# The order of the groups in the last layer of a four-layer graph network: the group with six neighbour levels first

## The chip, the cores and the metric

The kernel runs on one core of one Trainium2 chip. The metric is the device time of one execution in microseconds. The profiled execution is one more execution of the same program; all positions below ("at 4085.1") are microseconds from the start of its span.

## The reference, cut to what matters

Four graph layers, each with a residual and a layer norm (all in float32, 50000 nodes, 256 features):

```python
x = _layernorm(x + L0(x, src, dst, ...))   # sum over neighbours, two dense layers, batch norm
x = _layernorm(x + L1(x, edge_index, ...)) # two attention convolutions (4 heads, then 1 head)
x = _layernorm(x + L2(x, edge_index, ...)) # one attention convolution, relu
x = _layernorm(x + L3(x, edge_index, ...)) # one attention convolution
# an attention convolution:
h = x @ W
alpha = softmax over a node's edges of leaky_relu(a_src(h)[src] + a_dst(h)[dst])
out = segment_sum(alpha * h[src], dst) + bias
```

Each of 12500 edges is there in both directions, and each node has a loop. Most nodes have one neighbour or none, a few have up to six.

## The kernel before

**Tiling.** The nodes are sorted by their number of neighbours and lie in 49 groups of 8 columns x 128 partitions. The 26 lowest groups ("iso", called i below) have no neighbours: for them a convolution is a plain matrix product. The 23 others ("con", called C) have neighbour levels: `n_levels` is 1 for groups 0 to 15, 2 for 16 to 20, 3 for group 21 and 6 for group 22. A level of a group is one gather of a row of 264 floats for each of its 8 x 128 nodes.

**Stages of the second part.** After the first layer's dense part, five values of t are worked through for each group: t = 0 is the norm of layer 0, t = 1 and 2 the two convolutions of layer 1, t = 3 layer 2, and t = 4 layer 3, the last. C4.22 is group 22 at t = 4, i3.18 is iso group 18 at t = 3. For a con group, t > 0 needs the rows (`fast_rows`, products of the stage before) of all con groups, so no C4 gather may start before the last C3 product is stored (`rows_landed`). An iso group's stages depend on that group alone, and fill the steps between con groups.

**One list of steps.** `schedule` (L56) writes the whole order down as a list of units (one group at one t, or nothing), 259 steps long. Each engine walks through this list by itself, and for step s does its part of the units of steps a fixed distance behind:

- GpSimd (L1146 to L1152): the gathers that are due at s (`gather`, L1127, 8 indirect DMAs a level), then `scatter` of unit s-5 if its t is 4 (L1138 for a con group, L1142 for an iso group, 8 indirect DMAs each). All are issued on one queue in this order.
- VectorE (L1383 to L1393): `take` of unit s-6 (L1377, L1379: product plus kept input, iso groups at t = 1, 2), `value` of unit s-2 (for a con group `gathered`: multiplies L1303 and L1306, adds L1309, residual L1339), `spread` of unit s-2 (L1350 to L1357: sums for the norm; for iso groups at t = 1, 4 it waits for `iso_copy`), `weigh` of unit s (L1233 to L1244: logits, needs the gathered rows), `shift` of unit s-3 (L1365).
- ScalarE (L1480 to L1483): `scale` of unit s-3 (L1420, L1422), then `product` of unit s-5 (copies out of PSUM: L1450, L1453, `copy_iso` L1465) interleaved with `normalise` of unit s-4 (L1439), then the exponentials of unit s (L1413).
- TensorE (L1533 to L1542): transposes (L1505) and products (L1516, L1528, L1530) of unit s-5, for t < 4 alone.
- SyncE: loads of a group's own rows (L1068) and residuals (L1084), stores.

**What limits the gathers.** There are GOT = 6 buffers for gathered levels. `gather` of job n waits for `got_used` to reach n-5 (L1124), which VectorE raises with each add of a level (L1309). `gather_steps` (L179) gives the step of each job: three steps before its unit, each further level one step earlier, and not before the step at which the buffer comes free (unit of job n-6, plus TO_SUM = 2). A unit of an iso group is ready again LAG = 4 steps after its stage before.

**The order inside a layer.** `orders[t]` lists the con groups of a layer; `due` counts how many iso units shall have run before each. It grows by `2 * share` for each group at t = 4 (share = (130 - 32 - 48) / 115 = 0.43) and by `n_levels - 1`, so that a group of many levels gets as many other steps in front for its gathers. For groups of more than one level, a step without a ready iso unit stays empty (None) rather than being left out.

Of the kernel before, what the change touches and what calls it, by code (L numbers as in the profile page):

```python
# [50 lines left out]
def has_residual(v):  # L51

    return v.t == 0 or (v.con and v.t > 1)


def schedule(CON, ISO, n_levels, FLY, LAG, OWN=4):  # L56

    orders = {t: list(range(11)) + list(range(CON - 2, 10, -1)) + [CON - 1] for t in range(4)}  # L60
    orders[4] = list(range(11)) + list(range(CON - 1, 10, -1))
    between = 8
    total = 5 * ISO
    share = (total - 4 * between - 4 * (sum(n_levels) - CON)) / (5 * CON)

    turn = [(0, b, 0) for b in range(FLY)]
    spaced = []

    def next_iso():
        n = len(spaced)  # L70
        ready = [(at, b) for b, (t, g, at) in enumerate(turn) if g < ISO and at <= n]
        if not ready:
            return None
        b = min(ready)[1]
        t, g, _ = turn[b]
        turn[b] = (t + 1, g, n + LAG) if t < 4 else (0, g + FLY, n + LAG)
        return Unit(False, t, g)

    used, due = 0, 0.0
    for t in range(5):  # L80
        for g in orders[t]:

            due += (2 if t == 4 else 0.75) * share + (n_levels[g] - 1 if t else 0)
            while used < int(due):
                v = next_iso()
                if v is None and t and n_levels[g] == 1:
                    break
                used += v is not None
                spaced.append(v)
            spaced.append(Unit(True, t, g))  # L90
        if t < 4:
            for _ in range(between):
                v = next_iso()
                used += v is not None
                spaced.append(v)
            due += between
    while used < total:
        v = next_iso()
        used += v is not None
        spaced.append(v)  # L100
    i = k = r = w = job = pair = slot = row_pair = 0
    iso_slots = {True: 0, False: 0}
    holds = [None] * OWN
    loads, kept, moved = [0] * OWN, [0] * OWN, {}
    for s, v in enumerate(spaced):
        if v is None:
            continue
        v.s, v.i, v.pair, v.slot = s, i, pair, slot
        i += 1
        if v.con:  # L110
            v.k, v.b = k, k % OWN
            v.before, holds[v.b] = holds[v.b], v
            loads[v.b] += 1
            v.loads = loads[v.b]
            k += 1
            if v.t in (0, 2, 3):
                kept[v.b] += 1
                v.kept = kept[v.b]
            if v.t > 0:
                v.w, v.job, v.levels = w, job, n_levels[v.g]  # L120
                w += 1
                job += v.levels
            if v.t < 4:
                v.row_pair = row_pair
                row_pair += 4
                slot += 4
        else:
            if v.t < 4:
                v.iso_slot = iso_slots[v.t in (0, 3)]
                iso_slots[v.t in (0, 3)] += 2  # L130
                slot += 2
        if has_residual(v):
            v.r = r
            r += 1
        if v.t == 4:

            chain = (v.con, v.b if v.con else v.g % FLY)
            moved[chain] = moved.get(chain, 0) + 128
            v.moved = moved[chain]
        if v.t < 4:  # L140
            pair += 4
    return spaced
# [80 lines left out]
def fast_path(nc, ctx, a, out, n_nodes, n_loops, flag):  # L223
# [95 lines left out]
    with whole:  # L319
# [637 lines left out]
        TO_ROWS, TO_SENT = 6, 7  # L957
        LAG = TO_TAKE - TO_SUM
        units = schedule(CON, ISO, n_levels, FLY, LAG, OWN)
        steps = len(units)  # L960
        gather_at = gather_steps(units, 3, GOT, TO_SUM)
# [2154 lines left out]
```

How the kernel before makes its waits and increments, by code:

```python
    def at_least(e, name, n):  # L287
        if n > 0:
            e.wait_ge(sem(name), n + (goes_on[name][1] if name in goes_on else 0))
# [255 lines left out]
                    def settle():  # L545
                        e.wait_ge(sem("dve"), n_done[0])
# [616 lines left out]
                    def settle():  # L1163
                        e.wait_ge(sem("dve2"), n_done[0])
# [105 lines left out]
                    def gathered_single(v):  # L1270
# [1 line left out]
                        w = weight[v.w % 2]  # L1272
                        weights(v)
                        x = res[v.r % RES]
                        at_least(e, f"res_in{v.r % RES}", 16 * (v.r // RES + 1))
                        for j in range(NB):
                            o = own[v.b][:, j, 0:C]
                            ins = stt(out=o, in0=o, scalar=w[:, j:j + 1], in1=x[:, j, :], op0=ALU.mult, op1=ALU.add)
                            if j < NB - 1:
                                go(ins)
                        done(ins, "res_used")
                        e.wait_ge(sem("res_used"), v.r + 1)
                        settle()
                        for k in range(v.levels):
                            x = got[(v.job + k) % GOT]
# [5 lines left out]
                                    go(ins)  # L1291
                            done(ins, "got_used")
                            e.wait_ge(sem("got_used"), v.job + k + 1)
                            settle()
# [495 lines left out]
                @block.sync  # L1790
# [21 lines left out]
                            n += 16  # L1812
                    e.wait_ge(sem("edges_in"), 32)
                    e.wait_ge(sem("weights_in"), n)
```

## Time and profile before

| | |
|---|---|
| time before, median of 3 runs | 4893.64 us (4892.19 to 4897.81) |
| the profiled execution's own time | 4880.14 us |
| its span, first to last instruction | 4878.4 us |
| PE / DVE / ACT / GpSimd (POOL) busy | 73% / 64% / 49% / 64% of the span |
| POOL gathers L1127 | x936 to `f_got`, 1088.9 us |
| chain that ended last, whole span | POOL 12%, DVE 9%, PE 6% |

In the page's forty slices, the last seven (from about 4025 us) have POOL at 5, 8, 8, 8, 7, 6, ... tenths, while PE falls to 1 to 5 tenths. A busy share says little by itself here: an indirect DMA is counted busy for its own 0.95 us, and 0.30 us between two of them is not counted, though the queue is then full. So for POOL one has to look at the idle time in front of each instruction and at what ended it: "issue" means that it waited for nothing.

The views read are the chain of waits, the busy time by stretches, the groups by line in a stretch, and the timelines of each engine around the start of the last layer.

### The profile page before, as it was taken

To read this page: it belongs to the slowest core of one execution; us is meant where nothing else is said; L and a number is where in the kernel's file an instruction comes from. 1 tells how busy PE (TensorE), PEld (TensorE's weight loads), DVE (VectorE), ACT (ScalarE), POOL (GpSimd) and SP (SyncE) were. 2 spreads that over 40 slices of the span, in tenths; PEclk is the share of its full clock that TensorE was granted. 3 is DMA by queue.
4 is the path that set the end of the run, shared out by engine and by line. 5 is a ranking of instruction groups with operands and counts; after the bars stand their busy time and mean duration, and the time that the engine had idled before them with its cause. 6 is when DMAs were issued, how large, how long until landed. Compare 5 with 4: busy or idle time off the path is not lost. (4 is left out here: it accounts for less than half of the span.)

```text
span 4878.4 us, 54635 instructions
## 1 busy us (share of the span) xinstructions
PE 3582.6 (73%) x18056; PEld 2969.8 (61%) x18056; DVE 3135.6 (64%) x6324; ACT 2412.7 (49%) x5027; POOL 3142.6 (64%) x2666
## 2 busy tenths in 40 slices
PE   4999999888999599677776778857757857144352
PEld 4888888777888477556655556646646645033231
DVE  5876632222323788497785677764999668837774
ACT  1333333222333477576675657555656655433443
POOL 3225775877777787387572565534688555876887
PEclk9999999999999899889888889979989978576675
DMA  3223334555543699656673798756788854564552
GB/s 120 106 104 117 108 104 125 139 135 146 153 135 131 229 317 261 181 180 182 153 202 84 209 344 243 242 170 150 257 315 255 240 137 135 201 145 108 168 144 105
DMA packets 293701, 850.96 MB, mean 174 GB/s; under 512 B 61472, under 2 KB 171206, under 8 KB 238886
## 3 DMA queue, kind: packets, MB, share of 16 engines
q1 hardware_dynamic: 158278, 550.97, 30.6%
q0 software_dynamic: 129088, 292.36, 28.0%
q10 hardware_dynamic: 6048, 4.07, 0.3%
q8 instruction: 147, 2.41, 0.2%
q14 instruction: 140, 1.15, 0.1%
HBM read 520.08 MB, written 327.12 MB: 174 GB/s over the span
## 5 line engine op out<-in xcount | busy, mean ns | idle before, releaser
L1127 POOL DMA_INDIRECT f_got<-fast_rows,f_pos x936 | 1088.9, 1163 | 577.5 <-issue 279.6
L1516 PE MATMUL f_psum<-f_WG,f_xTs 128*128 128x264 f32 x2944 | 802.6, 405 | 215.6 <-ACT f_xTs L1453 154.5
L1528 PE MATMUL f_psum<-f_WG,f_xTs 128*128 128x256 f32 x2496 | 686.2, 408 | 228.0 <-ACT f_xTs L1453 183.6
L1516 PEld LDWEIGHTS f_psum<-f_WG,f_xTs 128*128 128x128 f32 x2944 | 525.6, 199 | 355.2 <-ACT f_xTs L1453 173.4
L929 PE MATMUL f_psum<-f_xT,f_W 128*128 128x256 f32 x3136 | 725.2, 385 | 1.3 <-ACT f_xT L871 1.3
L939 PE MATMUL f_psum<-f_W,f_hid 128*128 128x256 f32 x3136 | 711.2, 380 | 8.5 <-DVE f_z L787 8.5
L1528 PEld LDWEIGHTS f_psum<-f_WG,f_xTs 128*128 128x128 f32 x2496 | 460.5, 206 | 340.3 <-ACT f_xTs L1453 197.8
L939 PEld LDWEIGHTS f_psum<-f_W,f_hid 128*128 128x128 f32 x3136 | 597.6, 191 | 90.5 <-issue 8.9
L929 PEld LDWEIGHTS f_psum<-f_xT,f_W 128*128 128x128 f32 x3136 | 592.4, 194 | 77.1 <-ACT f_xT L871 1.7
L512 POOL DMA_INDIRECT f_xg<-x,f_perm x392 | 394.0, 1005 | 348.8 <-PE f_psum L920 201.4
L1505 PE MATMUL f_psum<-f_ident,f_iso 128*128 128x128 f32 x1664 | 266.5, 299 | 440.3 <-ACT f_iso L1439 440.3
L880 ACT ACTIVATE f_hid<-f_psum,f_b_col 128x256 f32<-128x256 f32 x784 | 307.6, 475 | 561.6 <-PE f_psum L929 561.6
L787 DVE COPY f_z<-f_psum 128x512 f32<-128x512 f32 x196 | 134.1, 689 | 695.2 <-PE f_psum L939 691.5
L1439 ACT ACTIVATE f_iso<-f_iso,f_norms 128x256 f32<-128x256 f32 x1040 | 547.6, 590 | 13.9 <-DMA out<-f_iso,f_perm 13.9
L1453 ACT ACTIVATE f_xTs<-f_psum 128x512 f32<-128x512 f32 x588 | 334.3, 592 | 419.3 <-PE f_psum L1505 419.3
L1505 PEld LDWEIGHTS f_psum<-f_ident,f_iso 128*128 128x128 f32 x1664 | 217.3, 156 | 490.5 <-ACT f_iso L1439 453.1
L1439 ACT ACTIVATE f_own<-f_own,f_norms 128x256 f32<-128x256 f32 x920 | 490.2, 591 | 0.0
L1350 DVE BATCH_NORM_STATS2 f_stats<-f_iso 128x6 f32<-128x256 f32 x1040 | 351.9, 411 | 160.0 <-ACT f_iso L1465 157.9
L1142 POOL DMA_INDIRECT out<-f_iso,f_perm x208 | 289.5, 1392 | 238.9 <-ACT f_iso L1439 178.3
L1127 POOL DMA_INDIRECT f_lists_buf<-fast_rows,f_pos x184 | 218.8, 1189 | 168.3 <-DMA fast_rows<-f_row 85.2
L1505 PE MATMUL f_psum<-f_ident,f_own 128*128 128x128 f32 x1472 | 217.1, 283 | 143.6 <-ACT f_own L1439 143.6
L1350 DVE BATCH_NORM_STATS2 f_stats<-f_own 128x6 f32<-128x256 f32 x920 | 311.7, 411 | 3.9
(253 smaller groups left out, 5875.3 us busy)
## 6 DMA issues: line engine op xcount, KB each, us to landing
f_res<-fast_x SPq DMA_DIRECT2D x118, 1024.0 KB
fast_rows<-f_row SPq DMA_DIRECT2D x92, 1056.0 KB, 6.5
f_own<-fast_rows SPq DMA_DIRECT2D x92, 1056.0 KB, 9.1
fast_x<-f_own SPq DMA_DIRECT2D x69, 1024.0 KB, 5.6
fast_x<-f_xg SPq DMA_DIRECT2D x49, 1024.0 KB, 6.2
fast_h<-f_z SPq DMA_DIRECT2D x49, 1024.0 KB, 4.3
f_iso<-fast_h SPq DMA_DIRECT2D x26, 1024.0 KB, 11.4
f_own<-fast_h SPq DMA_DIRECT2D x23, 1024.0 KB, 11.7
```

What stands on the lines that cost most here:

```text
L512: landed(e.indirect_dma_start(xg[b][:, j % NB, :], None, x_in, by_index(perm[:, j:j + 1])), f"x_in{b}")
L880: ins = e.activation(hid[n % 2][:, f, :], psum[:, at:at + 2 * P], ACT.Relu, bias=b1_col[:, f:f + 1])
L929: ins = e.matmul(psum[:, at:at + 2 * P], W1[:, k, f * P:(f + 1) * P], xT[n % 3][:, k, :], start=(k == 0), stop=(k == KC - 1))
L939: ins = e.matmul(psum[:, at:at + C], hid[n % 2][:, f, j * P:(j + 1) * P], W2[:, f, :], start=(f == 0), stop=(f == FC - 1))
L1127: landed(e.indirect_dma_start(got[n % GOT][:, j, :], None, rows_dram[v.t], by_index(pos[k][:, col:col + 1])), f"got_in{n % GOT}")
L1142: landed(e.indirect_dma_start(out, by_index(perm[:, col:col + 1]), value_of(v)[:, j, :], None), f"iso_moved{v.g % FLY}")
L1350: go(e.bn_stats(st[:, j, :], own[v.b][:, j, 0:C] if v.con else value_of(v)[:, j, :]))
L1439: ins = e.activation(y, x, ACT.Identity, bias=n[:, SH, j:j + 1], scale=n[:, RS, j:j + 1])
L1453: ins = e.activation(xT[n % 3][:], bank, ACT.Copy)
L1505: ins = e.transpose(psum[:, at:at + P], x, ident[:])
L1516: e.matmul(p[:, i * 512:i * 512 + RW], xT[n % 3][:, k, i * P:(i + 1) * P], WG[v.t + 1][:, k, :], start=(k == 0), stop=False)
L1528: e.matmul(p[:, at:at + C], xT[n % 3][:, k, i * P:(i + 1) * P], w, start=(k == 0), stop=False)
```

## The change

In the last layer (t = 4) the con groups run in the order 22, 0 to 10, 21, 20, ..., 11 instead of 0 to 10, 22, 21, ..., 11. Nothing else is edited; `gather_steps`, `load_steps` and `residual_steps` work out their steps from the new list.

```diff
@@ -58,7 +58,7 @@
     orders = {t: list(range(11)) + list(range(CON - 2, 10, -1)) + [CON - 1] for t in range(4)}
-    orders[4] = list(range(11)) + list(range(CON - 1, 10, -1))
+    orders[4] = [CON - 1] + list(range(11)) + list(range(CON - 2, 10, -1))
     between = 8
     total = 5 * ISO
```

The lists that come out of `schedule` and `gather_steps`, around the start of the last layer ("-" is an empty step, [..] the gathers and scatters that POOL issues at the step, in order; k0 is the first level):

```
before                                  after
192 i0.19   [scatter i4.16 at 193]      192 i0.19   [scatter i4.16 at 193]
195 i1.18   [scatter i17]               195 i1.18   [scatter i17]
196 i1.19                               196 i1.19
197 -                                   197 -
198 i1.20   [C0]                        198 i1.20
199 i2.18                               199 i2.18
200 i2.19   [C1]                        200 i2.19   [C22 k0]
201 C4.0                                201 -       [C22 k1]
202 i2.20   [C2]                        202 i2.20   [C22 k2]
203 C4.1                                203 i3.18   [C22 k3]
204 i3.18   [C3]                        204 i3.19   [C22 k4]
205 C4.2                                205 -       [C22 k5]
206 i3.19   [C4, scatter C0]            206 i3.20
207 C4.3                                207 i4.18
208 i3.20   [C5, scatter C1]            208 C4.22
209 C4.4                                209 i4.19
210 i4.18   [C6, scatter C2]            210 C4.0    [C0, C1]
211 C4.5    [C7]                        211 i4.20   [C2]
...                                     212 C4.1    [scatter i18]
220 C4.10   [C22 k0, scatter i20]       213 i0.21   [C3, scatter C22]
221 i0.23   [C22 k1, scatter C8]        214 C4.2    [scatter i19]
222 to 225  [C22 k2 to k5]              215 i0.22   [C4, scatter C0]
228 C4.22                               ...
230 i3.21   [C21 k0, k1, k2]            228, 229, 230 [C21 k0, k1, k2]
232 C4.21                               233 C4.21
235 C4.20                               236 C4.20
```

From C4.20 on the two lists are the same, one step apart (259 steps before, 260 after). Up to step 200 they are the same too, but for the gathers.

## Rows read from the trace of the kernel before

**Rows 1.** Chain of waits, stretch 3850 to 4880: shares by line, then start, length, what.
```profile
by line: POOL f_got L1127 22.4%; POOL out L1138 20.8%; issue 14.7%; POOL out L1142 7.9%; PE f_psum L1528 6.8%; POOL f_lists_buf L1127 4.9%; DVE f_got L1306 2.4%; DVE f_stats L1350 2.1%; DMA fast_rows<-f_row 1.9%; DVE f_own L1309 1.8%; PE f_
...
4392.00 10.42 DMA f_got<-fast_rows,f_pos
```

**Rows 2.** Timeline of POOL: start, length, what [idle before <- what ended it].
```profile
3990.88 0.98 POOL L1127 DMA_INDIRECT f_got<-fast_rows,f_pos  x1 [0.30 <-issue]
...
4039.68 0.95 POOL L1127 DMA_INDIRECT f_got<-fast_rows,f_pos  x1 [0.30 <-issue]
4085.08 1.00 POOL L1138 DMA_INDIRECT out<-f_own,f_perm  x1 [44.46 <-ACT f_own L1439]
...
4431.65 2.36 POOL L1127 DMA_INDIRECT f_got<-fast_rows,f_pos  x1 [28.46 <-DVE f_own L1309]
4434.32 2.00 POOL L1127 DMA_INDIRECT f_got<-fast_rows,f_pos  x1 [0.30 <-issue]
...
4863.43 0.97 POOL L1142 DMA_INDIRECT out<-f_iso,f_perm  x1 [0.30 <-issue]
```

**Rows 3.** Groups by line, POOL, 4085 to 4864.4: count, busy, mean ns, idle and its enders.
```profile
L1138 POOL DMA_INDIRECT out<-f_own,f_perm x184 | 236.2, 1284 | 100.2 <-issue 55.4 <-ACT f_own L1439 44.8
L1127 POOL DMA_INDIRECT f_got<-fast_rows,f_pos x200 | 234.1, 1171 | 89.1 <-issue 60.6 <-DVE f_own L1309 28.5
L1142 POOL DMA_INDIRECT out<-f_iso,f_perm x64 | 81.6, 1275 | 19.5 <-issue 19.5
L1127 POOL DMA_INDIRECT f_lists_buf<-fast_rows,f_pos x40 | 50.8, 1271 | 12.2 <-issue 12.2
```

**Rows 4.** Timeline of VectorE around the sum of C4.22.
```profile
4402.44 0.19 DVE L1237 TENSOR_TENSOR f_sums<-f_got,f_own 128x32 f32<-128x32 f32 x1 [13.08 <-DMA f_got<-fast_rows,f_pos]
...
4410.46 0.17 DVE L1357 TENSOR_TENSOR f_norms<-f_norms 128x8 f32<-128x8 f32 x1
...
4428.54 6.94 DVE L1309 TENSOR_TENSOR f_own<-f_own,f_got 128x2048 f32<-128x2048 f32 x3
...
4448.05 0.17 DVE L1357 TENSOR_TENSOR f_norms<-f_norms 128x8 f32<-128x8 f32 x1
```

**Rows 5.** Timeline of TensorE: first transposes of the products of i1.18 to i2.19, and a stall.
```profile
4022.89 1.04 PE L1505 MATMUL f_psum<-f_ident,f_iso 128*128 128x128 f32 x8
...
4033.86 1.04 PE L1505 MATMUL f_psum<-f_ident,f_iso 128*128 128x128 f32 x8
...
4046.23 1.09 PE L1505 MATMUL f_psum<-f_ident,f_iso 128*128 128x128 f32 x8 [1.72 <-ACT f_iso L1439]
4050.75 2.07 PE L1528 MATMUL f_psum<-f_WG,f_xTs 128*128 128x256 f32 x4 [3.43 <-ACT f_xTs L1450]
...
4056.75 1.03 PE L1528 MATMUL f_psum<-f_WG,f_xTs 128*128 128x256 f32 x4
...
4062.07 1.04 PE L1505 MATMUL f_psum<-f_ident,f_iso 128*128 128x128 f32 x8
...
4075.89 1.04 PE L1505 MATMUL f_psum<-f_ident,f_iso 128*128 128x128 f32 x8
...
4085.84 0.27 PE L1530 MATMUL f_psum<-f_bias_rows,f_ones_b 128*128 128x256 bf16 x1
```

**Rows 6.** Timeline of ScalarE at the stall of i1.20, and behind an exponential.
```profile
4049.25 0.30 ACT L1420 ACTIVATE f_norms<-f_norms,f_eps_col 128x8 f32<-128x8 f32 x1 [3.08 <-DVE f_norms L1357]
...
4064.21 0.26 ACT L1413 ACTIVATE f_weight<-f_weight 128x64 f32<-128x64 f32 x1 [2.86 <-DVE f_weight L1244]
```

**Rows 7.** Timeline of VectorE: a spread that waits for a copy; sums of C4.0, C4.1.
```profile
4024.15 2.71 DVE L1350 BATCH_NORM_STATS2 f_stats<-f_iso 128x6 f32<-128x256 f32 x8 [12.08 <-ACT f_iso L1465]
...
4027.41 0.17 DVE L1357 TENSOR_TENSOR f_norms<-f_norms 128x8 f32<-128x8 f32 x1
...
4050.29 2.29 DVE L1303 TENSOR_TENSOR f_own<-f_own,f_weight 128x2048 f32<-128x2048 f32 x1
...
4078.30 2.29 DVE L1303 TENSOR_TENSOR f_own<-f_own,f_weight 128x2048 f32<-128x2048 f32 x1
```

## Prediction

> **What bounds the kernel now.** I read the chain of waits first. Over the last 1030 us it consists mostly of POOL's indirect DMAs: gathers of two kinds 22.4% and 4.9%, scatters 20.8% and 7.9%, and 14.7% "issue", the pauses between them [rows 1]. So the last layer is bound by the queue of GpSimd, and no other engine's work shortens it unless it ends an idle stretch of that queue.
>
> The timeline of POOL then shows where that queue is full. From 4085.1 to 4864.4 (14.0 us before the span's end) every instruction but one starts 0.30 us after the one before; the exception is 28.46 us of idle time that an add of VectorE ends [rows 2, 3]. Before 4085.1 there is a second hole: five gathers from 3990.9 end at 4040.6, and then POOL is idle 44.46 us until C4.0 is normalised [rows 2]. From 4085.1 on there are 184 + 200 + 64 + 40 = 488 instructions, which is 61 batches, in 779.3 us, of which 28.5 idle: 750.8 us, 12.3 us a batch [rows 3].
>
> An uncontended batch of gathers takes 8 x 1.25 = 10.0 us, five in 49.7 us [rows 2]. The rest of the 12.3 is the lengthening of some instructions to 2.00 us and more. The clearest place is under the sum of C4.22: the gathers of C21 come at a pitch of 2.3 us, that of VectorE's adds and multiplies on 2048 elements (6.94 us for three), instead of 1.25 [rows 2, 4]. I take 1.08 us lost for each such VectorE operation that runs while POOL issues.
>
> So the end of the kernel is: the time at which POOL is released for good, plus its batches, plus what contention adds, plus any later hole, plus 14 us. The profiled execution took 4880.14 us against a median of 4893.64 us; I work in the trace's times, and put the difference on the median.
>
> **The change, part by part.** *What it removes.* C22's gathers leave the middle. There POOL issued k0 to k5 and then stood still, since the next gather (C21 k0) needs a buffer that C22's first add frees. That hole of 28.5 us goes [rows 2, 4]. After it, C21 k0 needs only C5's buffer, whose sum is then long past. The hole of 44.5 us at 4040.6 in its old form goes as well.
>
> *What it adds.* At step 200, right behind scatter i17, POOL issues C22 k0 to k5. C0's gather starts there at 3990.9 without a wait, so the rows have landed; the six buffers are those of C3.22, whose product must have been stored before that too, and its sum comes before its product. So six batches run from 3990.9 to 3990.9 + 6 x 10.0 = 4050.6 [rows 2]. The next on the queue is C0's gather (step 210), and it needs a buffer again: all six hold C22. It, and everything queued behind it (C1, C2, scatter i18, C3, scatter C22, ...), waits for C22's first add. C22's sum sits at VectorE's step 210, behind the spread of i4.18 (step 209), which waits until i3.18's product is copied out. So the question is when i3.18 is copied. Between i1.20 and that lie the products of i2.18, i2.19, i2.20 and i3.18, which in the old list have con groups between them.
>
> *The chain of iso products.* An undisturbed product takes 11.0 us from first transposes to the next ones: i1.18 from 4022.9 to 4033.9; i2.19 even 10.2 (4075.9 to 4086.1) [rows 5]. The product of i1.20 took 15.8 us, 4046.2 to 4062.1: after an empty step ScalarE first normalises i1.20 by itself, then waits 3.08 us for the spread of i2.19 before it may copy the transposes; TensorE stands 3.43 us, and the next four matmuls take 2.07 us where four later ones take 1.03 [rows 5, 6]. In the new list:
> - i1.20: as before, to 4062.1.
> - i2.18: before 13.8 us [rows 5], with 2.86 us behind an exponential of a con group [rows 6] that is no longer there. 11.0: to 4073.1.
> - i2.19: 10.4, to 4083.5.
> - i2.20: comes behind the empty step 201, as i1.20 came behind 197, with i3.19's spread in the place of i2.19's. I take its start gap of 1.7 and its 15.8 [rows 5]: to 4101.0.
> - i3.18: 11.0, to 4112.0, copied at about 4113.
> The spread of i4.18 behind it takes 3.3 us (4024.15 to 4027.6, a spread that waited for a copy in the same way [rows 7]), to 4117. From the end of the spread in front of C22's sum (4410.46 + 0.17) to POOL's restart (4431.65) it is 21.0 us: weights, seven multiplies, one add [rows 2, 4]. POOL restarts at 4138. The gathers of C22 have landed long before: last issue 4050.6, and 10.4 us for the landing, as in the chain [rows 1]. Its own rows are loaded early, since that load waits only for stored rows and a buffer.
>
> *The sum.* New hole: 4138 - 4050.6 = 87.4 us. Old holes: 44.5 + 28.5 = 73.0. Difference **+14.4 us**. The number of batches is the same (66 after 3990.9).
>
> Contention: the sum of C4.0 (four operations from 4050.3) and three of the four of C4.1 (from 4078.3) ran while POOL was idle anyway [rows 7]. Now C0's and C1's sums come after 4155, beside a full queue. Seven operations at 1.08: **+7.6 us**. The sum of C22 is half covered by the hole in both orders (its first add ends it). Bounds of a moved operation: nothing (it meets a pause) to its own 2.3 us (7 x 2.3 = 16), of which I take 1.08, as it is the row of the same pair of operations.
>
> On the ends of that bound there is a rule: by the Trainium skill ("SBUF — State Buffer", section "SBUF: two separate sides") a two-input VectorE operation and GpSimd share a port pair as an exclusive lock, "the other fully blocks". With a full block of 2.3 us an operation the sum would be about +30 instead of +22. The trace agrees that they exclude each other, but between two adds one indirect DMA gets through: the pitch is 2.3 us, not a standstill.
>
> *What is hidden.* Scatter i18 is fourth on the queue behind the restart. i4.18's shift sits behind C22's whole sum on VectorE, which ends some 17 us after the restart (4431.65 to 4448.2 before [rows 2, 4]), its normalisation 5 us later: 22 us. POOL has then C0, C1, C2 to issue, over 30 us, so it is not late; if that cover were gone it would cost the difference. Scatter C22 comes two batches later still. C4's, C5's gathers and the rest find buffers freed six jobs earlier. The own load of C(k) waits for the scatter of C(k-5), as before. SyncE's loads of i0.21 to i0.23 wait for takes of i2.18 to i2.20, which come earlier than before. So I expect a full queue from 4138 to the end, and the tail (C20 to C11) as it was, later by one amount. The one step more costs nothing: it is empty.
>
> Together +22.0 us: POOL's last instruction at about 4886, span about 4900, and the median 4893.64 + 22.0 = **4915.6 us**.
>
> **The rivals.**
> *(a) The iso chain is as quick as it can be: no change.* If i1.20 and i2.20 need no more than 11 us (the copy of transposes not held by a spread) the restart comes about 10 to 13 us earlier: 4125 to 4128, a hole of 76, and with contention +9 to +12; with C0's sums meeting half the contention +5. 4899 to 4905. For it: TensorE's work in a product is 10.2 us [rows 5]. Against: the stall comes from the order of ScalarE's steps, and i2.20's place has the same neighbours. "Within 0.2%" ends at +9.8.
> *(b) The iso chain is slower.* If two further products take 15.8 us, as TensorE or ScalarE waits at each, +10: 4925; with the full lock as well, 4934. The units i1.18 to i1.20 already stood without con groups between them, and one of the three took long, the one that I count as long again [rows 5]; so this is the lesser case.
> *(c) Faster: the removed hole counts alone.* Should C22's first add come before the front hole costs more than the old one, by a chain that does not go through i3.18, the middle hole is a pure gain. Restart at 4040.6 + 44.5 + 10 = 4095 would make the new hole 44.5 and the time -28.5 + 7.6 = -21: 4873. It is faster by 0.2% from a restart before 4106. Against it: VectorE's order puts i4.18's spread first, and four products at 10.2 from 4062 give i3.18 at 4103 and POOL at 4128. It would need the products of the front to be finished earlier by work that ran before 4046 (ScalarE and TensorE less held up by C4.0 and C4.1). I see only 3 us of that [rows 6].
> *(d) The change does not do what it says*, since another wait ends the hole in the middle: C21's gathers are still three levels at three steps. Their buffers are C5 to C7's, whose sums are some six batches back, so 70 us of cover. If a hole of 10 us stayed, 4926, inside (b).
>
> **How the numbers follow.** Forecast 4915.6, chance 0.50, own range 4904 to 4925. (b) and (d) 0.15, to 4938. (a) 0.21, 4884 to 4904. (c) 0.14, under 4884; the arithmetic gives it less, but errors of 30 us in a chain of five products that no trace shows in this order are possible. A measurement of this kernel tells about 0.2%, 9.8 us, from no change. The forecast, (b) and (d) are slower: 0.65; (a) is the same: 0.21; (c) faster: 0.14. The range 4886 to 4938 leaves out most of (c) and a tenth above.
>
> **What would show it.** In the new profile: six gathers from 3991 to 4051 without a pause; then one idle stretch of POOL of 87 us ended by an add L1309; no idle over 1 us from there to the end (in particular none near C21's gathers); 60 batches at about 12.4 us; first transposes of i2.20 near 4085 and of i3.18 near 4101. The prediction is wrong if POOL restarts before 4120 or after 4155, if a second hole shows, or if the mean of a batch leaves 12.2 to 12.7 us.

## The result: 0.35% slower, 15 us

| | before | changed |
|---|---|---|
| median of 9 runs | 4891.27 us (4884.42 to 4897.81) | 4906.44 us (4900.94 to 4917.08) |
| ratio of times, 95% interval | | 1.0035 (1.0024 to 1.0045) |
| span of the profiled execution | 4878.4 us | 4904.2 us |
| first C4 gather to the end of the last scatter | 3990.9 to 4864.4 = 873.5 us | 3998.9 to 4890.1 = 891.2 us |
| idle time of POOL in that stretch (holes) | 44.5 + 28.5 = 73.0 us | 85.0 us |
| busy time of its 528 indirect DMAs | 640.7 us | 645.9 us |

The forecast was 4915.6 us, +22.0 on the median then known (4893.6), with 4904 to 4925 as its own range; 4906.44 lies in that range, near its lower end. Against the before runs of the comparison +15.2 came out, and the ratio makes it +17.1. The spans differ by 25.8, but 8 us of that is there already when the first C4 gather starts, after code that is the same in both kernels: that part drifts between executions (last section). The stretch from the first C4 gather on is the cleaner measure: **+17.7 us = 12.0 (holes) + 5.2 (busy time)**, the rest being ends and pauses.

Timeline of POOL in the changed kernel (start, length, what, [idle before <- what ended it]), the answer to [rows 2]:

```profile
3998.94 0.98 POOL L1127 DMA_INDIRECT f_got<-fast_rows,f_pos  x1 [0.30 <-issue]
...
4057.75 0.95 POOL L1127 DMA_INDIRECT f_got<-fast_rows,f_pos  x1 [0.30 <-issue]
4143.71 2.36 POOL L1127 DMA_INDIRECT f_got<-fast_rows,f_pos  x1 [85.01 <-DVE f_own L1309]
4146.37 2.02 POOL L1127 DMA_INDIRECT f_got<-fast_rows,f_pos  x1 [0.30 <-issue]
...
4889.14 0.97 POOL L1142 DMA_INDIRECT out<-f_iso,f_perm  x1 [0.30 <-issue]
```

One hole instead of two. It begins when C22's sixth gather is issued (4058.7) and an add of VectorE (L1309) ends it; from there to the last scatter nothing else stops the queue. POOL's waits of the stretch (what waited <- for what: total us, times, longest), first the two that hold the holes of the kernel before, then the largest of the changed kernel; the lines left out are pauses of 0.3 us:

```profile
POOL out L1138 <- ACT f_own L1439: 44.8, 2, 44.5
POOL f_got L1127 <- DVE f_own L1309: 28.5, 1, 28.5
```

```profile
POOL f_got L1127 <- DVE f_own L1309: 85.0, 1, 85.0
POOL f_got L1127 <- issue: 70.4, 231, 0.3
POOL out L1138 <- issue: 55.4, 182, 0.3
```

Busy time by stretches in the changed kernel, where the columns are the stretch, its length, then PE, PEld, DVE, ACT and POOL busy us (instructions), granted share of the TensorE clock, DMA share, GB/s:

```profile
4058.70:4143.70 85.00, 65.41 (x336) 52.39 (x336) 49.90 (x105) 44.24 (x90) 0.00 (x0) 0.86 0.16 13
4143.70:4890.10 746.40, 260.37 (x1170) 203.82 (x1170) 513.69 (x1016) 304.14 (x656) 600.46 (x480) 0.65 0.52 158
```

In the hole TensorE is busy 77% of the time and POOL not at all. Behind it the roles are exchanged: the 480 indirect DMAs and the pauses of 0.30 us between them fill the stretch, and TensorE has 35%.

### The profile page after: what moved, and what is told of

It reads as the page before. It is cut to its first block and busy times, and to the rows that moved or that the text cites. A ratio compares the mean times of both kernels' runs of the same rounds, so it can differ in the third digit from the quotient of the medians.

```text
span 4904.2 us, 54635 instructions
## 1 busy us (share of the span) xinstructions
PE 3584.4 (73%) x18056; PEld 2970.4 (61%) x18056; DVE 3136.7 (64%) x6324; ACT 2413.0 (49%) x5027; POOL 3150.2 (64%) x2666
## 5 line engine op out<-in xcount | busy, mean ns | idle before, releaser
L1127 POOL DMA_INDIRECT f_got<-fast_rows,f_pos x936 | 1100.5, 1176 | 633.0 <-issue 279.0
```

What stands on the lines that cost most here:

```text
L1127: landed(e.indirect_dma_start(got[n % GOT][:, j, :], None, rows_dram[v.t], by_index(pos[k][:, col:col + 1])), f"got_in{n % GOT}")
```

## The experiments

The layer's time is read below as two numbers from each trace: the holes (idle over 1 us of POOL from the first C4 gather on) and the stretch, the length from that gather to the end of the last scatter. A stretch is its holes plus POOL's busy time plus 158 to 160 us of pauses. Times are given as ratios because the runs of the kernel before that were made beside each group of experiments had medians of 4878.49, 4885.31 and 4892.81 us. Line numbers in the experiments' traces are up to five higher, where the edit adds lines. The theory is that of the prediction: POOL's queue is the bound, a hole is ended by VectorE's add, and VectorE reaches it in the order of the list. The rivals stand with each run.

| run | time / before, 95% interval | holes, us | stretch, us |
|---|---|---|---|
| before | 1 | 44.5 + 28.5 | 873.5 |
| changed | 1.0035 (1.0024 to 1.0045) | 85.0 | 891.2 |
| after_again | 1.0036 (1.0021 to 1.0051) | 84.0 | 890.8 |
| front3 | 1.0011 (1.0001 to 1.0021) | 58.2 + 4.1 + 1.3 | 872.4 |
| front1 | 1.0065 (1.0048 to 1.0082) | 10.7 + 48.5 + 3.0 + 32.7 | 903.9 |
| front1_even | 1.0027 (1.0017 to 1.0036) | 9.7 + 50.0 + 9.5 + 14.3 | 891.3 |
| even_lead6 | 0.9977 (0.9967 to 0.9986) | 48.8 + 4.9 | 859.3 |
| after_lead6 | 1.0047 (1.0030 to 1.0063) | 84.3 | 892.9 |
| no_residual (leaves work out) | 1.0003 (0.9994 to 1.0013) | 85.4 | 871.8 |
| before_lead5 | 0.9977 (0.9967 to 0.9986) | 34.8 + 19.9 | 859.1 |
| before_lead8 | 0.9947 (0.9930 to 0.9963) | 7.6 + 16.9 + 23.9 | 849.8 |
| before_lead8_again | 0.9951 (0.9935 to 0.9968) | 6.7 + 16.9 + 24.3 | 850.2 |

The 10.7 and 9.7 in front of the first gather lie ahead of the other runs' start of the stretch; there the stretch begins with a gather that stands before scatter i17, so it has 67 batches instead of 66. In the runs with 66 batches, ratio and stretch give the same change to within 4 us, but for front3: its ratio says 5 us over before, its stretch 1 us under, and its profiled run (4876.07 us) was 8.6 us quicker than its median.

### The changed kernel once more

> The changed kernel again, unedited, beside the two below on one chip. Theory (hole 85 instead of 73 us, contention up 5): 17 us above before in the time and 17 to 18 from the first C4 gather to the last scatter. If the 15 us of the first comparison were an accident of the chip, the two would come out the same.

The hole, the stretch and the ratio came out the same beside fresh runs of before (4911.09 against 4892.81 us). The difference is the change's.

### What ends the hole: fewer units in front of C4.22

```diff
-            due += (2 if t == 4 else 0.75) * share + (n_levels[g] - 1 if t else 0)
+            extra = 3 if t == 4 and g == CON - 1 else n_levels[g] - 1      # front3; 1 in front1
+            due += (2 if t == 4 else 0.75) * share + (extra if t else 0)
```

> The changed kernel, but C4.22 gets 3 instead of 5 steps in front, so it stands at step 205 instead of 208 (in front of i3.20 and i4.18). Theory (POOL's hole ends with C22's first add, and VectorE reaches that only behind the iso products that stand in front): VectorE then comes to it behind the spread of i3.19 (ended 4095.5 in the changed kernel's trace) instead of that of i4.18 (4122.7), 27 us earlier. Hole 58 us instead of 85, time 27 us under the changed kernel, about 10 us under the kernel before (4880). Rival (six gathers in a row need this long to land and be worked off, whatever stands in front): hole stays 85 us, time as the changed kernel, 15 us above before.

> The same with 1 step instead of 5: C4.22 at step 203, behind i2.20. Theory: VectorE reaches its sum behind the take of i2.18 (about 4082 in the changed kernel's trace), 41 us earlier than 4122.7: hole 44 us, time 41 us under the changed kernel, about 24 us under the kernel before (4867). The rows have landed by 4069, so the landing does not hold it yet. Rival (hole fixed by the six gathers): 85 us, 15 us above before.

POOL's waits in the two:

```profile
POOL f_got L1128 <- DVE f_own L1310: 58.2, 1, 58.2
...
POOL out L1139 <- ACT f_own L1440: 4.1, 1, 4.1
POOL out L1143 <- ACT f_iso L1440: 1.3, 1, 1.3
```

```profile
POOL f_got L1128 <- DVE f_own L1310: 48.5, 1, 48.5
...
POOL out L1143 <- ACT f_iso L1440: 32.7, 1, 32.7
```

The hole in front moved as the theory said: 85 to 58.2 for two units fewer (58 expected), and 48.5 with four fewer (44 expected). The rival, a hole fixed by the six gathers, falls. The time didn't follow. By the ratios front3 gained 12 us on the changed kernel instead of 27, and front1 lost 15 instead of gaining 41. In front3's trace the stretch is 19 us shorter: 27 less of hole in front, but 5 more in two holes at the end and 3 more of busy time. In front1 the answer is at the other end of the layer:

```profile
4833.28 0.97 POOL L1139 DMA_INDIRECT out<-f_own,f_perm  x1 [0.30 <-issue]
4866.93 0.97 POOL L1143 DMA_INDIRECT out<-f_iso,f_perm  x1 [32.68 <-ACT f_iso L1440]
```

POOL has scattered everything else by 4834.3 and then waits for the last iso groups. The five steps in front of C22 are not padding; they also pull iso units forward. With one step, i4.24 and i4.25 stand at steps 257 and 260 behind all con groups, while their chain of five stages needs 4 steps each. So the steps in front buy a full queue at the end with a hole at the beginning. I had priced only the hole in both forecasts.

### The same place, with the iso units where they were

```diff
+            extra = n_levels[g] - 1
+            if t == 4 and g in (CON - 1, 0, 1, 2, 3):
+                extra = 1
+            due += (2 if t == 4 else 0.75) * share + (extra if t else 0)
```

> front1 had its hole of 48.5 us in front but a new one of 32.7 us before the scatter of i24, since its iso units ran late. Here C4.22 stands at step 203 as in front1, and the four steps saved in front stand one each before C0 to C3, so that from C4.20 on the list is that of the kernel before. Theory (the front steps pulled iso units forward; without them the last ones end late): hole of about 48 us in front, none over 5 us in the last 100 us. New risk: C0's and C1's gathers are the only batches between the restart and scatter C22 (whose norm came 41 us behind the restart in front1), so a hole of about 10 to 15 us there. Time 5 us under before, between -15 and +5. Rival (the tail hole of front1 comes from C22's early place itself): 25 us or more before the scatter of i24 again, 20 us above before.

The tail hole is gone (nothing over 1 us behind scatter C0), which settles what it came from. But two new ones of 9.5 and 14.3 us stand before scatters C22 and C0. In this list POOL has only the gathers of C0 and C1 between the restart and scatter C22, and only that of C2 between the two scatters, and ScalarE's normalisations come later than that.

```profile
POOL f_got L1130 <- DVE f_own L1312: 50.0, 1, 50.0
POOL out L1141 <- ACT f_own L1442: 23.7, 2, 14.3
```

The forecast of about -5 us was missed by some 18 us. It had one such hole of 10 to 15; there were two, and the first gather's 9.7 was not foreseen. That gather stands ahead of scatter i17 here, so it waits for the last stored rows: in front1, where it does so too, the last store is issued at 3978.5 and takes 4.7 us to land, and the gather starts at 3983.2.

### Asking for the gathers earlier

```diff
-        free = v.s - lead if free is None else min(v.s - lead, free - 1)
+        far = 6 if v.t == 4 else lead                  # 5, 6 or 8
+        free = v.s - far if free is None else min(v.s - far, free - 1)
@@
+        if v.t == 4:
+            steps[n] = max(steps[n], 196)              # the step that stores the last C3 rows
```

> front1_even, with the gathers of t = 4 asked for 6 instead of 3 steps ahead (not before step 196). Theory: C2's gather now stands in front of scatter C22 and fills 10 us of the small hole there, the rest as front1_even. Sum of holes about 50 us instead of 73 before, contention up 8: time 15 us under before. Rival (POOL's order matters no more once its holes are small): as front1_even.

Holes 53.7, the time 11 to 12 us under before, where 15 was expected. With its iso units spread and the gathers asked for early, C22 first beats the kernel before by 0.23%. That is not an equal comparison of the two orders, as the kernel before asks for its gathers 3 steps ahead. With 5 steps the old order is as quick (859.1 us against 859.3), with 8 it is quicker; both orders at the same lead were not run.

> The changed kernel with the gathers of t = 4 asked for 6 steps ahead, as in the quicker versions of both orders. Theory (asking earlier helps only where a hole is cut by it; here one hole alone is left and C22's first add ends it): hole 85 us as before, time within 5 us of the changed kernel. Rival (an earlier place of the gathers is worth something everywhere): 10 to 20 us under the changed kernel, as with the two other orders.

In the changed kernel as it is, the same lead does nothing: 84.3 us of hole, 892.9 us. Where one wait for an add is the only hole, no batch can be moved in front of it, as each gather behind it needs one of the six buffers and each scatter a normalisation that comes later.

> The kernel before, with the gathers of t = 4 asked for 5 instead of 3 steps ahead (not before step 196). Nothing else moves. Theory (the two holes are places in a queue): C5's gather comes in front of scatter C0 and fills 10 of the 44.5 us; in the middle C22 k5 comes two scatters earlier, which fill 10 of the 28.5 us. Holes 34 and 18, time 20 us under before (4871). Rival (POOL is not what bounds the layer, the holes are slack): nothing, 4891.

```profile
POOL out L1141 <- ACT f_own L1442: 35.1, 2, 34.8
...
POOL f_got L1130 <- DVE f_own L1312: 19.9, 1, 19.9
```

Both old holes fell by 9 to 10 us each, as said (34 and 18 expected), without any engine's work changing. The stretch is 14.4 us shorter and the median 12.6, where 20 was expected. The holes gave 18.3 of it, but the busy time of the same 528 instructions rose from 640.7 to 644.3 us, which that forecast had left out. That the holes are slack is ruled out.

> The kernel before, with the gathers of t = 4 asked for 8 steps ahead (not before step 196). C5, C6 and C7 now stand in front of scatter C0. Theory: C6's gather waits for C0's first add (4058 in the trace before, 27 us before C0 is normalised), C7's for that of C1 (4085). The hole of 44.5 us becomes two of about 8 and 15 us; in the middle C22 k5 comes three batches earlier: hole 18 us or less. Holes together 42 instead of 73, contention up 7: 24 us under before, 8 to 12 us under before_lead5. Rival (C7's gather in front of scatter C0 holds the queue as long as the old wait did): no gain over before_lead5.

> The kernel before with the gathers of t = 4 asked for 8 steps ahead, once more beside the two above. Theory: holes about 48 us instead of 73, 25 us under before and 42 under the changed kernel.

```profile
4068.85 2.37 POOL L1130 DMA_INDIRECT f_got<-fast_rows,f_pos  x1 [7.62 <-DVE f_own L1312]
...
4096.87 2.37 POOL L1130 DMA_INDIRECT f_got<-fast_rows,f_pos  x1 [16.90 <-DVE f_own L1312]
```

The first hole, which had ended with C0's normalisation, splits into two that end with the first adds of C0 and C1: 24.5 us instead of 44.5 (23 expected). The middle one is 23.9, not 18. In the kernel before, VectorE waits 13.08 us there for the last of C22's rows, until 4402.4 [rows 4]. Now the rows are in time, and what it waits for is a product of the iso chain, on which the spread of i2.22 hangs:

```profile
4393.36 1.23 DVE L1380 TENSOR_TENSOR f_iso<-f_psum,f_iso 128x1024 f32<-128x1024 f32 x1 [1.69 <-PE f_psum L1533]
4394.62 2.71 DVE L1353 BATCH_NORM_STATS2 f_stats<-f_iso 128x6 f32<-128x256 f32 x8
```

That spread stands in front of C22's sum in both lists; here it ends at 4398.0, 21 us before the restart at 4419.0, so the iso chain sets the hole. The version is **0.5% quicker than the kernel before (0.9947 and 0.9951)**, 0.85% quicker than the changed one, and the quickest of this case.

### The price of contention

```diff
+                            elif v.t == 4:
+                                o, x = o[:, 0:1, 0:8], x[:, 0:1, 0:8]
+                                done(tt(o, o, x, ALU.add), "res_used")
                             else:
                                 done(tt(o, o, x, ALU.add), "res_used")
```

> The changed kernel, with the residual add of the 23 con groups at t = 4 (L1339, 2.29 us each on VectorE, all beside a full POOL queue) cut to 8 elements; the residual is left out of those groups' output. It is the last operation of each sum, so it is in no chain that ends the hole. Theory (each such operation costs the POOL queue 1.08 us): 23 x 1.08 = 25 us under the changed kernel, 10 us under before (4881), and a batch 0.4 us shorter. Rival full lock (the queue stands for the whole 2.3 us): 53 us under the changed kernel. Rival no contention: nothing.

Groups of POOL behind the hole, changed kernel and then this one (count, busy us, mean ns of one, idle and its enders):

```profile
L1127 POOL DMA_INDIRECT f_got<-fast_rows,f_pos x192 | 239.3, 1247 | 143.2 <-DVE f_own L1309 85.0 <-issue 58.2
L1138 POOL DMA_INDIRECT out<-f_own,f_perm x184 | 222.8, 1211 | 56.1 <-issue 55.4 <-ACT f_own L1439 0.6
```

```profile
L1127 POOL DMA_INDIRECT f_got<-fast_rows,f_pos x192 | 220.7, 1150 | 143.6 <-DVE f_own L1309 85.4 <-issue 58.2
L1138 POOL DMA_INDIRECT out<-f_own,f_perm x184 | 218.2, 1186 | 56.1 <-issue 55.8 <-ACT f_own L1442 0.3
```

The 23 adds are all but gone (8 elements, 0.17 us each; the outputs of these groups lack their residual), and POOL's own instructions became shorter: 645.9 to 626.1 us busy over the stretch, at the same hole and the same count. That is 19.8 / 23 = **0.86 us for each 2.29 us operation**; the stretch fell by 19.4 us and the ratio from 1.0035 to 1.0003, about 16 us. "No contention" is out, and so is a loss of the operation's whole length: it would have given 53. The rate taken (1.08) was a quarter too high.

## Why the prediction held

*What bounds the layer.* Held. The changed queue is full behind the hole, and the kernel before with its gathers asked for earlier got quicker through shorter holes, with each engine's work as it was. (The digits of POOL in the page's last seven slices are 5, 8, 7, 6, 8, 8, 7, and not as given above; nothing rests on them.) One thing left out is the tail: the queue stays full there because the iso units are far enough ahead. front1 shows what it costs when they are not.

*The hole.* Held. 87.4 us forecast, 85.0 and 84.0 measured. Taken from the start of the first C4 gather (3990.9 before, 3998.9 after, 8.1 us apart), its links came out like this:

| | forecast | measured less 8.1 |
|---|---|---|
| first transposes of i2.18 | 4062.1 | 4062.4 |
| of i2.20 | 4085.2 | 4083.8 |
| of i3.18 | 4101.0 | 4099.9 |
| spread of i4.18 done | 4117 | 4114.6 |
| POOL restarts | 4138 | 4135.6 |

TensorE's timeline in the changed kernel, the answer to [rows 5]:

```profile
4091.93 1.09 PE L1505 MATMUL f_psum<-f_ident,f_iso 128*128 128x128 f32 x8 [1.15 <-ACT f_iso L1439]
4096.59 2.08 PE L1528 MATMUL f_psum<-f_WG,f_xTs 128*128 128x256 f32 x4 [3.58 <-ACT f_xTs L1453]
...
4108.00 1.04 PE L1505 MATMUL f_psum<-f_ident,f_iso 128*128 128x128 f32 x8
```

The long product of i2.20 is there, 16.1 us instead of the usual 10 to 11, with a stall of 3.58 us (3.43 at i1.20 in the kernel before) and the same slow matmuls behind it (2.08 us for four, 2.07 before). ScalarE waited 3.64 us for the spread of i3.19 in front of it, as the forecast had it. The slow matmuls are a matter of TensorE's clock, which the prediction carried along in the 15.8 us without naming it. In both kernels the granted clock is 0.50 of full speed, the lower of its two levels (1.2 GHz), in the 4 us behind this stall, and 1.00 (2.4 GHz) in the product that follows here. First the changed kernel's two stretches, then that of the kernel before (columns as in the section on the result):

```profile
4096.60:4100.50 3.90, 3.90 (x10) 2.81 (x11) 0.00 (x0) 1.40 (x3) 0.00 (x0) 0.50 0.00 0
4108.00:4118.00 10.00, 9.75 (x58) 7.95 (x57) 7.18 (x28) 7.10 (x13) 0.00 (x0) 1.00 0.01 2
```

```profile
4050.70:4054.70 4.00, 3.95 (x10) 2.83 (x11) 4.00 (x2) 1.88 (x4) 0.00 (x0) 0.50 0.01 2
```

So of the 6 us that this product takes over a usual one, 3.6 are the stall and about 2 (an estimate: half of these 3.9 us) the clock behind it. The 15.8 was taken over because i2.20 has the same neighbours in the list, and this is what separated the forecast from rival (a). No run leaves the empty step out at i2.20's place, so that the empty step is the cause rests on two cases, i1.20 and i2.20. The products of i2.18 (10.1 us) and i3.18 (10.1) were 0.9 us quicker than the 11.0 that I took from i1.18; these two terms and a start gap of 1.1 instead of 1.7 make up the 2.4 us of difference, and smaller ones cancel. The last link was exact: 21.0 us from the spread's end (4122.7) to the restart (4143.7), as in [rows 2, 4].

VectorE in front of the restart, the answer to [rows 4] and [rows 7]:

```profile
4119.32 2.71 DVE L1350 BATCH_NORM_STATS2 f_stats<-f_iso 128x6 f32<-128x256 f32 x8 [3.52 <-ACT f_iso L1465]
...
4125.10 2.29 DVE L1303 TENSOR_TENSOR f_own<-f_own,f_weight 128x2048 f32<-128x2048 f32 x1
4127.31 4.49 DVE L1306 TENSOR_TENSOR f_got<-f_got,f_weight 128x2048 f32<-128x2048 f32 x2
...
4140.64 4.62 DVE L1309 TENSOR_TENSOR f_own<-f_own,f_got 128x2048 f32<-128x2048 f32 x2
```

The spread of i4.18 waits for the copy of i3.18, and C22's sum follows it at once.

*Contention.* 7.6 us forecast, 5.2 measured as busy time. The term was mis-sized: 1.08 us an operation was read under the six-level sum, the densest place. Over many single sums it is 0.86 by no_residual, and if all of the difference is put on the seven moved operations they came to 5.2 / 7 = 0.74. The Trainium skill ("SBUF — State Buffer", section "SBUF: two separate sides") says that one side "fully blocks" the other; for a VectorE operation with two SBUF inputs it says so only against a GpSimd operation that reads SBUF, a condition that the prediction left out. Whether an indirect DMA meets it, no run here shows. The trace has one indirect DMA of 2.02 us for each operation under C22's sum: between two operations POOL gets its turn. So a block for as long as an operation runs isn't contradicted, but it costs the queue 0.86 to 1.08 us, and not the 2.3 that the prediction worked out for it.

*What was called hidden* stayed hidden, at the scatter of i18 by luck. The forecast had i4.18 normalised 22 us behind the restart, with over 30 us of gathers as cover. It was normalised 36.6 us behind it (4180.3), and the scatter started at 4184.9, with 4.6 us to spare. The wait left out is this:

```profile
4167.84 0.19 DVE L1237 TENSOR_TENSOR f_sums<-f_got,f_own 128x32 f32<-128x32 f32 x1 [7.42 <-DMA f_got<-fast_rows,f_pos]
4168.82 0.26 ACT L1413 ACTIVATE f_weight<-f_weight 128x64 f32<-128x64 f32 x1 [33.93 <-DVE f_weight L1244]
```

In the list the logits of C4.0 stand in front of i4.18's shift on VectorE, and C4.0's exponentials in front of its normalisation on ScalarE; both had to wait for rows that POOL could ask for only after the restart. The normalisation itself took 10 us instead of 5, between the copies of another product. It was covered because contention stretched the three batches to 41.2 us; at the 30 us of undisturbed ones the scatter would have come some 6 us late (an estimate: 36.6 less 30). No hole arose at C21.

*The rivals.* (a), a quick iso chain, fell with i2.20's product: POOL restarted at 4135.6, and (a) asked for 4125 to 4128. (b), a slower one, did not come. (c) needed a restart before 4106; it was at 4135.6. (d), a hole that stays at C21, was not there. None of the signs of being wrong came: one hole, the restart between 4120 and 4155, and 12.4 us for the mean of the 60 batches behind it. The whole in the stretch: +17.7 against +22.0, with 2.4 us less in the hole and 2.4 less in contention, against 0.5 more in pauses.

## What to carry to other kernels

When one queue is the bound, list its holes and, for each, which instruction of which engine ends it and what stands before that instruction in that engine's own order; that chain gives the new hole to within 3 us here. An edit that trades two holes of 73 us together for one of 85 loses; what won here is to let other entries of the queue stand in front of the one that waits: asking for the gathers 8 steps ahead took 25 us off with no other change. And steps that look like padding in a list may be what keeps another chain early: look at the far end of the stretch when you take them out. A step called hidden wants the same chain worked out as the hole: here a wait that had been left out came within 4.6 us of opening a second one.

## What the runs showed that I had not expected

The same code up to the last layer ends at quite different times: in the ten traces that have it at the same place in the queue, the first C4 gather lies anywhere from 3986.7 to 4004.8 us. Nothing before it differs between these kernels, and two traces of one kernel (the changed one) had it at 3998.9 and 4004.6. A difference of 10 us between two spans says nothing here. Against that, the stretch behind it repeats to less than a microsecond: 891.2 and 890.8 for the changed kernel, 849.8 and 850.2 for before_lead8. What makes the earlier part drift was not looked into.

The slowing of indirect DMAs is a large sum: the 488 of them from 4085.1 on in the kernel before have a mean of 1.17 to 1.28 us [rows 3] where undisturbed ones take 0.94 to 0.97, so some 135 of the last layer's 873 us are lost to it. VectorE runs about 116 operations of 128x2048 elements beside the full queue in that time; at the measured 0.86 us that would be 100 of the 135 (an estimate), and no run shows where the rest comes from. The 135 us are more than all of its holes together, and no run that computes everything had a busy time under 640 us.
